# A new order of VectorE's and ScalarE's work in the top-k feed-forward stage of a four-part transformer block

### What is the reference?

```python
def _L0_ffn_ref(x, W_syn, b_syn, W_out, b_out, gamma, beta):
    ...
    x_flat = x.reshape(-1, D)
    z = x_flat @ ternary_quant(W_syn).T + b_syn
    k = max(1, int(N * (1.0 - TARGET_SPARSITY)))
    topv, _ = jax.lax.top_k(z, k)
    thresh = topv[:, -1:]
    hidden = jnp.where(z >= thresh, jax.nn.relu(z), 0.0)
    out = hidden @ ternary_quant(W_out).T + b_out
    out = out.reshape(B, S, D)
    return layernorm(x + out, gamma, beta)
...
x = x + _L0_ffn_ref(_layernorm(x, axis=-1), ...)
```

### What was edited?

In each turn VectorE's list goes from masking, norm of `t+2`, marks and repair, first `z` slice, third new trial, residual, ... to residual, norm of `t+2`, masking, marks, third new trial, repair, scaled tokens (`norm_rest`), fourth new trial, `post_first`, and only then the first two `z` slices. `check` is split into `mark_bad` and `repair`, with other work between them. On ScalarE the fourth count (`evaluate(t, k, 3)`) goes ahead of the first two copies of the transposed hidden values, and the fifth ahead of the copies that follow. The tail behind the last turn is put in the same order, and SyncE's holds count on the semaphore `passed`.

```diff
-        passed, passed_sp = sem("passed"), sem("passed_sp")
+        passed = sem("passed")
...
                 evaluate(t, k, 2)
                 if more_ln:
                     ln_root(t + 2)
+                evaluate(t, k, 3)
                 if prev:
                     evict_hidden(t - 1, 0)
                     evict_hidden(t - 1, 1)
-                evaluate(t, k, 3)
+                evaluate(t, k, 4)
                 if more_ln:
                     high_half(t + 2)
                 if prev:
...
                     evict_hidden(t - 1, 3)
                 if prev2:
                     y_root(t - 2)
-                evaluate(t, k, 4)
                 evaluate(t, k, 5)
...
-            def check(t, k):
-
+            def mark_bad(t):
 
                 dve.wait_ge(v_set, t + 1)
                 nc.vector.tensor_scalar(bad[:, 0:1], vsum[:], float(2 * TOPK - 2 - N), None, ALU.is_lt).then_inc(bad_set, 1)
                 nc.vector.tensor_scalar(bad[:, 1:2], vsum[:], float(2 * TOPK - N), None, ALU.is_gt).then_inc(bad_set, 1)
+
+            def repair(t, k):
+
                 dve.wait_ge(bad_full, t + 1)
                 nc.vector.tensor_copy(flag[:], tb[0][0:1, 0:1]).then_inc(flag_set, 1)
...
             def tile(t, k, prev, prev2, more_z, more_ln):
-                if prev:
-                    hide(t - 1, 1 - k)
+                if prev2:
+                    residual(t - 2)
                 if more_ln:
                     norm_first(t + 2)
                 if prev:
-                    check(t - 1, 1 - k)
-                if more_z:
-                    evict_z(t + 1, 1 - k, 0)
+                    hide(t - 1, 1 - k)
+                    mark_bad(t - 1)
                 next_try(t, 2)
-                if prev2:
-                    residual(t - 2)
+                if prev:
+                    repair(t - 1, 1 - k)
                 if more_ln:
                     norm_rest(t + 2)
-                if more_z:
-                    evict_z(t + 1, 1 - k, 1)
                 next_try(t, 3)
                 if prev2:
                     post_first(t - 2)
                 if more_z:
+                    evict_z(t + 1, 1 - k, 0)
+                    evict_z(t + 1, 1 - k, 1)
+                next_try(t, 4)
+                if more_z:
                     evict_z(t + 1, 1 - k, 2)
-                next_try(t, 4)
                 if prev2:
                     post_rest(t - 2)
...
             tiles(dve, tile)
+            residual(TILES - 2)
             hide(TILES - 1, 0)
-            residual(TILES - 2)
+            mark_bad(TILES - 1)
+            repair(TILES - 1, 0)
             post_first(TILES - 2)
-            check(TILES - 1, 0)
             post_rest(TILES - 2)
```

More of the change, by code:

```diff
@@ L1038, in finish @@
             def finish(t, last):
-                hold(sp, yo_set, t + 2, passed_sp)
+                hold(sp, yo_set, t + 2, passed)
                 sp.dma_start(one(x2_t, t), yo[:]).then_inc(y_st, 16)
@@ L1046, in tile @@
                 if more_ln:
-                    hold(sp, xn_set, t + 2, passed_sp)
+                    hold(sp, xn_set, t + 2, passed)
                     sp.dma_start(x_in[:], one(x1_t, t + 2)).then_inc(x_ld, 16)
```

### Where does the old version spend its time?

One profiled execution on the slowest core, in us unless ns is written; L12 is line 12 of the kernel. 1 busy time (PEld: TensorE's weight loads), 2 busy tenths in 40 slices (PEclk: granted clock), 3 DMA queues, 4 the chain that ended last, 5 costly groups with the idle time before them and its releaser, 6 DMA issues. The chain is left out here.

```text
span 4351.8 us, 62583 instructions
## 1 busy us (share of the span) xinstructions
PE 4085.3 (94%) x19148; PEld 2238.1 (51%) x19148; DVE 2515.8 (58%) x6162; ACT 1878.9 (43%) x4055; POOL 312.9 (7%) x225
## 2 busy tenths in 40 slices
PE   7999999999999999999994999996699999999998
PEld 3555555555555555555552444443455555555554
DVE  3644635536356264462635788885566666666665
ACT  2423424324244242432424666764354555554554
POOL 0000000000000000000001112112300000000000
PEclk9999999999999999999996999998899999999998
DMA  5103121031120311313003000001301111101110
GB/s 150 50 30 91 42 81 55 31 104 36 64 79 21 106 44 37 85 43 90 32 6 114 25 29 32 33 29 62 123 28 34 36 34 36 34 28 35 36 34 10
DMA packets 150608, 224.98 MB, mean 52 GB/s; under 512 B 8522, under 2 KB 77770, under 8 KB 149761
## 3 DMA queue, kind: packets, MB, share of 16 engines
q1 hardware_dynamic: 150401, 222.43, 16.7%
HBM read 178.96 MB, written 43.45 MB: 51 GB/s over the span
## 5 line engine op out<-in xcount | busy, mean ns | idle before, releaser
L1459 PE MATMUL b_o<-b_w_out,b_hT 128*128 128x512 f32 x800 | 350.6, 596 | 20.6 <-DVE b_y L1331 20.6
L796 PE MATMUL a_pj<-a_xT,a_wqo 128*128 128x400 f32 x1024 | 360.9, 505 | 6.5 <-issue 5.8
L832 PE MATMUL a_pj<-a_wv,a_cT 128*121 128x512 f32 x768 | 360.8, 592 | 0.0
L832 PE MATMUL a_pj<-a_wk,a_cT 128*121 128x512 f32 x768 | 354.3, 596 | 0.9 <-DVE a_cT L517 0.9
L2145 PE MATMUL c_pj<-c_wvT,c_cT 128*121 128x512 f32 x768 | 352.2, 595 | 0.0
L900 PE MATMUL a_pj<-a_qo,a_wqo 128*128 128x400 f32 x1024 | 350.0, 500 | 0.7 <-DVE a_qo L601 0.7
L2142 PE MATMUL c_pj<-c_cT,c_wkT 128*128 128x361 f32 x1024 | 344.0, 474 | 0.0
L1137 ACT ACTIVATE b_sgn<-b_w_raw,b_nt 128x2048 bf16<-128x2048 f32 x150 | 299.9, 1999 | 51.7 <-DVE b_nt L1264 34.4
L356 ACT ACTIVATE a_qo<-a_pj,a_bqw,a_qw 128x400 f32<-128x400 f32 x128 | 87.6, 685 | 501.4 <-PE a_pj L796 501.4
L1783 ACT ACTIVATE c_p<-c_p,c_low 100x361 f32<-100x361 f32 x512 | 301.6, 592 | 5.7 <-DVE c_low L2023 5.3
L342 ACT COPY a_pT<-a_tb 121x384 f32<-121x384 f32 x256 | 122.5, 479 | 412.9 <-PE a_tb L876 411.4
(11 more groups left out here) (260 smaller groups left out, 6310.7 us busy)
## 6 DMA issues: line engine op xcount, KB each, us to landing
a_wqo<-in_L_xattn_Wq_dram SPq DMA_DIRECT2D x32, 1024.0 KB, 5.1
a_wqo<-in_L_xattn_Wo_dram SPq DMA_DIRECT2D x32, 1024.0 KB, 5.3
ctxT<-a_cT SPq DMA_DIRECT2D x32, 726.0 KB, 3.9
c_cT<-ctxT SPq DMA_DIRECT2D x32, 726.0 KB, 4.8
a_c_in<-in_ctx_dram SPq DMA_DIRECT2D x32, 484.0 KB
c_f_in<-in_L_ffn_factors_dram SPq DMA_DIRECT2D x8, 1024.0 KB, 5.6
a_c_in<-in_ctx_dram SPq DMA_DIRECT2D x32, 238.0 KB
a_x_in<-in_x_dram SPq DMA_DIRECT2D x8, 800.0 KB
```

The lines of the kernel that those rows point to most:

```text
L796: last = nc.tensor.matmul(pj_bank(part, u)[:, 0:GT], wq_set(h // 4)[:, c, h % 4 * HD:(h % 4 + 1) * HD], xT[:, c, :], start=c == 0, stop=c ...
L832: last = nc.tensor.matmul(out, cT[:, jn % 2, c, e * EW:(e + 1) * EW], w[:, c, :], start=c == 0, stop=c == DC - 1)
L1459: mm = nc.tensor.matmul(ob[:], hT[:, m, :], w_out[:, m, :], start=m == 0, stop=m == NC_ - 1)
```

### How long did it take before?

| | |
|---|---|
| time, median of 3 runs | 4351.81 us (4347.69 to 4357.06) |
| time of the profiled execution | 4353.57 us |
| span of the profiled execution | 4351.8 us |
| busy TensorE, VectorE, ScalarE over the span | 94%, 58%, 43% |
| busy TensorE in 2600 to 2800 us (second stage) | 185.04 of 200 us |
| busy VectorE in the same stretch | 165.72 us |
| busy ScalarE in the same stretch | 138.24 us |
| granted TensorE clock in the same stretch | 1.00 |
| matmuls of `hidden_out` (L1459) | 800, 350.6 us busy, 596 ns each |

### What was expected?

TensorE was taken to bind the second stage at 23.5 us a turn; 1.7 to 1.9 us saved in 22 turns (37 to 43 us) plus 1 to 2 us in the tail gave 4352 - 42 = 4310 us; predicted 4311 us, range 4300 to 4327.

### Did it help?

New time over old: 0.9881, so faster.

The kernel after takes 4301.97 us (median of 5 runs, 4300.10 to 4304.15) against 4351.87 us before (median of 5 runs): 49.9 us less, a ratio of 0.9881 with a 95% interval of 0.9869 to 0.9894. The profiled execution spans 4300.1 us, 51.7 us less than before.

A forecast was written before the change was run, and what follows sets the result against it.

The forecast's parts named there:

- both waits vanish: Second stage, TensorE: with tokens about 2 us and the output bank about 3 us earlier, waits of 1.04 and 0.90 us vanish.
- TensorE's own work is 25.4 - 1.9 = 23.5 us: Second stage: a 25.4 us turn less TensorE's two standstills leaves about 23.5 us of its own work.
- VectorE may fall to 22.7 us, then TensorE alone binds: Second stage: VectorE's own work of about 23.4 us may fall to 22.7 us a turn, leaving TensorE binding at 23.5 us.
- the tokens take 1.33 us while GpSimd adds: Scaled tokens on VectorE: 1.33 us beside GpSimd's residual addition, 0.545 us at best; moving the residual ahead separates them.
- marks cost 0.2 us a turn: Second stage: marks now follow residual, norm and masking, about when TensorE asks for them; may cost 0.2 us a turn.
- 1 to 2 us in the tail: Tail behind the last turn: 1 to 2 us saved, on top of the 22 full turns.
- an earlier fifth count: ScalarE's fifth count starts earlier, against VectorE's wait for ScalarE's count, read as 1.2 us a turn.
- The way to a slower kernel that the prediction named, late marks: Later marks and transposed-value copies make TensorE wait 2.5 us a turn where 1.9 are removed: +13 us, 4365 us; slower 0.02.

### Why was the prediction right in the sum, and where it was not?

The prediction was 4311 us (4300 to 4327); 4301.97 us was measured, inside the range and near its lower end. It forecast a gain of 41 us and 49.9 us came.

**The cause.** TensorE's two standstills of each turn, 1.04 us for the scaled tokens and 0.83 us for the residual sum (18.7 and 14.9 us in 18 turns of 2450 to 2900 us), were on the path, and they are gone: TensorE was busy for 185.04 of 200 us before and for 199.43 us after, and the turn fell from 25.46 to 23.22 us. A loop had set them: TensorE's row count, then VectorE's list from the repair to the residual sum, then TensorE's second matmul. Before, VectorE read the row count at 2702.05 us and finished the residual sum 7.76 us later, and TensorE's second matmul stood waiting for it:

```profile
2702.05 0.15 DVE L1294 CAST b_flag<-b_t 1x1 int32<-1x1 f32 x1 [0.59 <-PE b_t L1465]
...
2709.07 0.74 DVE L1331 SCALAR_TENSOR_TENSOR b_y<-b_o,b_scale,b_xr 128x512 f32<-128x512 f32 x1
```

After, the same part of the list takes 3.27 us, and the sum is there 2.27 us before the second matmul starts:

```profile
2702.75 0.14 DVE L1296 CAST b_flag<-b_t 1x1 int32<-1x1 f32 x1
...
2705.27 0.75 DVE L1333 SCALAR_TENSOR_TENSOR b_y<-b_o,b_scale,b_xr 128x512 f32<-128x512 f32 x1
```

The new order works with both parts of the change, and neither does it alone. VectorE's new order without ScalarE's took 4392.38 us, 42 us more than before, some 20 us of it because TensorE's clock fell in 12 of 19 turns; ScalarE's new order without VectorE's took 4348.84 us, no difference; both take 4301.97 us. VectorE now comes to its fourth new trial early, and needs ScalarE's fourth count there. Behind two copies, that count comes 4.0 us too late.

**The step "both waits vanish": right.** The trace after has no wait of TensorE for tokens or residual sum between 2450 and 3150 us.

**The step "TensorE's own work is 25.4 - 1.9 = 23.5 us": too large by 0.4 us.** A turn of the kernel after in which TensorE waits for nothing takes 23.10 us (2725.78 to 2748.88, from marks to marks), and the mean turn 23.22 us. A standstill costs more than its idle time: the idle time is counted from the end of the last matmul ahead of it, and in an unbroken stream the next matmul starts before that end. The timeline of the kernel before, around both standstills:

```profile
2705.42 1.03 PE L1440 MATMUL b_z<-b_w_syn,b_lo 128*128 128x512 f16 x4
...
2707.51 0.66 PE L1429 MATMUL b_x<-b_ident,b_xn 128*128 128x128 f32 x4 [1.07 <-DVE b_xn L1230]
...
2708.00 1.04 PE L1450 MATMUL b_t<-b_ident,b_h 128*128 128x128 f32 x8
...
2709.87 14.00 PE L1459 MATMUL b_o<-b_w_out,b_hT 128*128 128x512 f32 x32 [0.83 <-DVE b_y L1331]
```

and the same steps of the kernel after:

```profile
2706.11 1.03 PE L1443 MATMUL b_z<-b_w_syn,b_lo 128*128 128x512 f16 x4
2706.98 0.60 PE L1432 MATMUL b_x<-b_ident,b_xn 128*128 128x128 f32 x4
2707.41 1.04 PE L1453 MATMUL b_t<-b_ident,b_h 128*128 128x128 f32 x8
2708.29 13.90 PE L1462 MATMUL b_o<-b_w_out,b_hT 128*128 128x512 f32 x32
```

From start to start the first pair takes 2.09 us before and 0.87 us after, a loss of 1.22 us where the idle time says 1.07; the second pair, transposes and second matmul, takes 1.87 us before and 0.88 us after, a loss of 0.99 us where the idle time says 0.83. That is 0.15 to 0.16 us more for each. The group of four matmuls shows the same: it is 1.03 us long and the next group starts 0.87 us behind it. The Trainium skill, "TensorE: Matmul & The Clock Gate", sections "Single matmul latency" and "Back-to-back issue gap", gives a bf16 matmul at full clock a latency of (398 + N) / 2.4 ns and a spacing of N / 2.4 + 2.5 ns, where N is its number of columns. Their difference is an estimate of 163 ns, and the trace agrees with its 0.15 to 0.16 us, as far as the profile's ends of matmuls, which are modelled, can show it. The two standstills together account for 0.31 us of the 0.4 us. The turns gave 45.0 us where some 40 were forecast, and this term is the main reason.

**The step "VectorE may fall to 22.7 us, then TensorE alone binds": wrong.** VectorE is as full as TensorE: in the kernel after it waits for no other engine between 2450 and 2900 us, and its list fills the turn of 23.2 us. Two things were overlooked. The wait for ScalarE's count was read as 1.2 us a turn out of a stretch that holds the last turns too, where single waits reach 3.4 us; in 2450 to 2900 us it is 17.0 us in 18 turns, 0.94 us, so that VectorE's own work before was some 23.7 us and not 23.4. And the addition now lengthens the masking, from 2.35 to 2.55 us. With the 0.79 us that the tokens lose this makes some 23.1 us. The test of it: with the residual alone put back in its late place the tokens took 1.34 us again, 0.79 us more, and the turn grew by 0.79 us, to 24.01 us, with TensorE waiting 0.86 us a turn for the marks; the kernel took 4317.94 us, 16 us more than with the residual at the head. That the sum held although it named one binding engine where there are two is in part luck: the two lists came out within some 0.1 us of each other.

**The step "the tokens take 1.33 us while GpSimd adds": right, and weightier than its place in the prediction, where it only gave VectorE slack.** With nothing moved on VectorE and the addition alone held until the tokens were written, the old kernel took 4335.28 us, 17.0 us less. With the residual alone moved to the head of the turn it took 4331.97 us, 20.3 us less. The Trainium skill, "SBUF — State Buffer", section "SBUF: two separate sides", describes the pair of ports that VectorE and GpSimd share as a lock: a VectorE instruction in a two-port mode, or with two inputs in SBUF against a GpSimd instruction that reads it, and a GpSimd instruction hold it for their whole length, and the loser waits. The trace agrees in both directions: tokens begun at 2706.12 us end at 2707.45, 0.28 us behind an addition that began first; an addition begun 0.16 us behind the masking takes 3.32 us instead of 1.27 and ends 1.14 us behind it. The later instruction is lengthened by 0.13 to 0.27 us less than the overlap with the earlier one: 0.79 of 1.05 us, 0.20 of 0.41 us and 2.05 of 2.18 us.

**The step "marks cost 0.2 us a turn": right in kind, about half in size.** The marks come just in time in one turn and late in the next. From the last group of the z matmuls to the adding of the marks it is 0.96 us in the first of these two turns, as in every turn of the kernel before (0.95 to 0.96), and 1.17 us in the second:

```profile
2701.51 1.03 PE L1443 MATMUL b_z<-b_w_syn,b_lo 128*128 128x512 f16 x4
2702.47 0.19 PE L1467 MATMUL b_t<-b_ones,b_bad 128*1 128x1 f32 x2
...
2724.61 1.03 PE L1443 MATMUL b_z<-b_w_syn,b_lo 128*128 128x512 f16 x4
...
2725.78 0.19 PE L1467 MATMUL b_t<-b_ones,b_bad 128*1 128x1 f32 x2
```

That is 0.21 us in every second turn, 0.1 us a turn, and it stands in no bracket of idle time.

**The step "1 to 2 us in the tail": 6.7 us came.** In the last turn before the change TensorE stood still for marks that VectorE set behind the residual sum; they now come ahead of it:

```profile
3005.09 0.19 PE L1464 MATMUL b_t<-b_ones,b_bad 128*1 128x1 f32 x2 [5.10 <-DVE b_bad L1292]
```

```profile
2952.77 0.19 PE L1467 MATMUL b_t<-b_ones,b_bad 128*1 128x1 f32 x2
```

The first row is before, the second after. The 5.10 us are gone from that place, partly given back by a wait of 1.81 us for a copy of ScalarE.

**What the prediction left out.** It counted an earlier fifth count as ScalarE's part of the gain. The earlier fourth count is the condition for VectorE's new order, which the slower kernel with VectorE's new order alone shows; the residual alone, moved to the head of the turn, gave its 20.3 us without it. The way to a slower kernel that the prediction named, late marks, is how that kernel loses: TensorE waits 2.1 us a turn for them, and VectorE, which sets them, has lost 4.0 us a turn to its wait for ScalarE. Nor did the prediction count what TensorE's clock costs once such waits stand in its way: 1.6 to 1.7 us in each turn in which it fell.

What stays open is how much of the 49.9 us belongs to each smaller move of VectorE: with the z slices alone put back the kernel took 4310.26 us, so they are worth some 8 to 9 us, but the parts don't add up, and the split of marks and repair was not tried alone.

### What carries over to other kernels?

Where several engines pass work round in a loop, follow the loop from one wait of the busiest engine back to itself, and price a new order by every engine's place in it: an order that brings one engine early to a result of another is worth nothing, or costs, until that result comes early too. Price a standstill of TensorE from start to start and not by its idle time, and look for late work in the same way. When one instruction has two durations, look at what GpSimd does beside it: holding one addition back by 0.85 us a turn was worth 17 us here, with no step of VectorE moved.

### What did the runs show of the hardware that was not expected?

- VectorE and GpSimd block each other in either direction, by which starts first: tokens 0.546 or 1.34 us, masking 2.35 or 2.55 us, addition 1.27 or 3.31 us. The z slice, which reads the bank of a matmul and one tile of memory, begins ahead of another addition of GpSimd in every turn and delays it by nothing: 0.74 and 1.27 us.
- In the kernel with VectorE's new order alone TensorE's clock fell to its lower level in 12 of 19 turns, behind standstills of 1.91 to 1.94 us in 8 of 10 and of 2.24 to 2.31 us in 4 of 9; the next group of four matmuls took up to 1.91 us instead of 1.03, and the turn 1.6 to 1.7 us more. In the kernel before, with standstills of 1.07 us and less, it stayed at 1.00 in 2450 to 2800 us.
- The idle time that the profile shows ahead of a matmul is 0.15 us short of what the standstill costs, and a delay of 0.21 us shows no idle time at all.
